# Attention on one core: the product of probabilities and values issued in two bursts of half a slot's columns

## The diff under test

Each slot's values step is cut at column 256 of the slot: a piece that crosses it becomes two. The first half is issued where the whole step was, the second behind the next query entry. A semaphore that counted slots now counts halves, and those who wait for it count twice. First and last bank use are marked by the first and last piece.

```diff
+def parts_of(segs):
+
+    out = []
+    for low in (0, 256):
+        cut = [(block, a + max(low - at, 0), a + min(low + 256 - at, b - a), max(at, low)) for block, a, b, at in placed(segs)]
+        out.append([(block, a, b, at) for block, a, b, at in cut if a < b])
     return out
...
-            def values(v, s, slot, base):
+            def values(v, s, part, slot, base):
 
-                pe.wait_ge(exp_done, NK * v + (s + 1) * PAIRS)
...
+                if part == 0:
+                    pe.wait_ge(exp_done, NK * v + (s + 1) * PAIRS)
...
-                for n, (kb, a, b, at) in enumerate(segs):
+                pieces = parts_of(KEY_SLOTS[s])[part]
...
+                for n, (kb, a, b, at) in enumerate(pieces):
                     h = a // 512
                     for j in range(GH):
                         mm = nc.tensor.matmul(out_bank[h][32 * j:32 * j + VW, a - h * 512:b - h * 512], v_unit[slot][:, kb, j % GV, :],
...
                 mm.then_inc(pv_done, 1)
...
                         done = step - 1 - VALUES_AFTER
-                        if done >= 0 and done % PAIRS == 0:
-                            values(v, done // PAIRS, c % SETS, c * NS)
-                        elif done < 0 and (done + NK) % PAIRS == 0 and before is not HEAD:
-                            values(v - 1, (done + NK) // PAIRS, (c - 1) % SETS, (c - 1) * NS)
+                        if done >= 0:
+                            values(v, done // PAIRS, done % PAIRS, c % SETS, c * NS)
+                        elif before is not HEAD:
+                            values(v - 1, (done + NK) // PAIRS, (done + NK) % PAIRS, (c - 1) % SETS, (c - 1) * NS)
...
-                act.wait_ge(pv_done, NS * v + HALF_DONE[h] + 1)
+                act.wait_ge(pv_done, NK * v + PAIRS * (HALF_DONE[h] + 1))
...
-                        act.wait_ge(pv_done, NS * v + s - PROB_SETS + 1)
+                        act.wait_ge(pv_done, NK * v + PAIRS * (s - PROB_SETS + 1))
```

More of the change, by code:

```diff
@@ L538 @@
 VALUES_AFTER = 2
+HALF_FIRST = [min(s for s, segs in enumerate(KEY_SLOTS) if any(a // 512 == h for _, a, _ in segs)) for h in range(2)]
 HALF_DONE = [max(s for s, segs in enumerate(KEY_SLOTS) if any(a // 512 == h for _, a, _ in segs)) for h in range(2)]
@@ L550, in placed @@
         at += b - a
+    return out
+def parts_of(segs):
[3 more added lines that the diff above has]
+        out.append([(block, a, b, at) for block, a, b, at in cut if a < b])
     return out
@@ L647, in stage @@
                 if not isinstance(u, int) or u >= SETS:
-                    pool.wait_ge(pv_done, NS * (u - SETS + 1))
+                    pool.wait_ge(pv_done, NK * (u - SETS + 1))
                 src = units[:, bass.ds(u, 1), 0:TPB * GV * VW].rearrange("p a (t g e) -> p (a t) g e", t=TPB, g=GV)
@@ L727, in key @@
                 mm.then_inc(k_scores_ready, 1)
-            def values(v, s, slot, base):
-                pe.wait_ge(exp_done, NK * v + (s + 1) * PAIRS)
[L732 to L743, removed]
-                for n, (kb, a, b, at) in enumerate(segs):
+            def values(v, s, part, slot, base):
+                if part == 0:
+                    pe.wait_ge(exp_done, NK * v + (s + 1) * PAIRS)
+                    if s in DIAGONAL:
+                        pe.wait_ge(diagonals_masked, MASKS_TO[-1] * v + MASKS_TO[s])
+                    if s == 0:
+                        pe.wait_ge(v_staged, v + 1)
+                        if first(v):
+                            pe.wait_ge(banks_cleared, 2)
+                        else:
+                            pe.wait_ge(out_copied, 2 * v - 1)
+                    if s == HALF_FIRST[1] and not first(v):
+                        pe.wait_ge(out_copied, 2 * v)
+                pieces = parts_of(KEY_SLOTS[s])[part]
+                last = {a // 512: (i, n) for i, cut in enumerate(parts_of(KEY_SLOTS[s])) for n, (_, a, _, _) in enumerate(cut)}
+                for n, (kb, a, b, at) in enumerate(pieces):
                     h = a // 512
@@ L747, in values @@
                         mm = nc.tensor.matmul(out_bank[h][32 * j:32 * j + VW, a - h * 512:b - h * 512], v_unit[slot][:, kb, j % GV, :],
-                                              probs[(base + s) % PROB_SETS][j // 2][:, j % 2, at:at + b - a], start=(s == half_first[h]),
-                                              stop=(s == HALF_DONE[h] and n + 1 == max(m + 1 for m, g in enumerate(segs) if g[1] // 512 == h)))
+                                              probs[(base + s) % PROB_SETS][j // 2][:, j % 2, at:at + b - a],
+                                              start=(s == HALF_FIRST[h] and part == 0), stop=(s == HALF_DONE[h] and (part, n) == last[h]))
                 mm.then_inc(pv_done, 1)
@@ L797, in _ @@
                 before = order
-            for s in range(NS - 1 - (VALUES_AFTER - 1) // PAIRS, NS):
-                values(UNITS - 1, s, (UNITS - 1) % SETS, (UNITS - 1) * NS)
+            for n in range(NK - 1 - VALUES_AFTER, NK):
+                values(UNITS - 1, n // PAIRS, n % PAIRS, (UNITS - 1) % SETS, (UNITS - 1) * NS)
             freed(pe, UNITS, [], before, 0)
```

## The computation

```python
scores = einsum('bnth,bnsh->bnts', q, k) * (1.0 / sqrt(h))      # h = 16, T = 1024
scores = where(causal, scores, -inf)
attn = softmax(scores, axis=-1)
out = einsum('bnts,bnsh->bnth', attn, v)
```

## Baseline

| what | value |
|---|---|
| median time | 1956.5 us |
| profiled execution, its own time | 1955.44 us |
| span of its trace | 1953.7 us |
| busy over the span: PE, DVE, ACT, POOL | 1723.3, 1301.4, 902.3, 478.6 us |
| 220 to 400 us (180 us): PE, DVE, ACT, POOL | 159.69, 147.97, 116.19, 42.26 us |
| granted TensorE clock in that stretch | 1.00 |
| exponentials (L820) between 220 and 590 us | 236, mean 1025 ns |
| values matmuls (L747), all | 3072, 305.2 us busy |
| starts of successive values bursts | 404.67, 407.99, 411.02, 414.34, 417.37, 420.39 us |
| query entry with two masked diagonals, start, then its values burst | 413.62, 414.34 us |

### One profiled run, no edit

One profiled execution on the slowest core, in us unless ns is written; L12 is line 12 of the kernel. 1 busy time (PEld: TensorE's weight loads), 2 busy tenths in 40 slices (PEclk: granted clock), 3 DMA queues, 4 the chain that ended last, 5 costly groups with the idle time before them and its releaser, 6 DMA issues. The chain is left out here.

```text
span 1953.7 us, 31136 instructions
## 1 busy us (share of the span) xinstructions
PE 1723.3 (88%) x11648; PEld 962.9 (49%) x11648; DVE 1301.4 (67%) x2152; ACT 902.3 (46%) x1154; POOL 478.6 (24%) x851
## 2 busy tenths in 40 slices
PE   6978888888888899799988888888878589999998
PEld 3544444444434355344444444444434268888886
DVE  5588888888862645455588888888837966545454
ACT  3105666666675433211026666666673243434332
POOL 4312122122121311442311222222225553100000
PEclk9978999999999999899969999999998889999999
DMA  8441223313300000125604355355205232000000
GB/s 315 132 113 28 46 35 51 52 29 51 52 4 1 0 1 1 55 104 129 175 2 59 46 67 65 48 60 68 36 2 170 76 69 55 22 1 22 1 22 22
DMA packets 57875, 111.78 MB, mean 57 GB/s; under 512 B 19687, under 2 KB 20727, under 8 KB 57224
## 3 DMA queue, kind: packets, MB, share of 16 engines
q1 hardware_dynamic: 54104, 98.81, 24.9%
q0 software_dynamic: 2048, 9.51, 1.6%
q10 hardware_dynamic: 1584, 1.57, 0.2%
HBM read 77.36 MB, written 32.51 MB: 56 GB/s over the span
## 5 line engine op out<-in xcount | busy, mean ns | idle before, releaser
L820 ACT ACTIVATE att_probs<-banks 128x1024 f32<-128x1024 f32 x576 | 567.7, 1025 | 371.5 <-PE banks L725 371.5
L862 DVE TENSOR_REDUCE att_chunk_max<-banks 128x2 f32<-128x1024 f32 (+2 forms) x640 | 626.5, 1008 | 124.7 <-PE banks L715 74.4
L705 PE MATMUL banks<-att_k_stack,att_q_stack 48*128 48x512 f32 (+3 forms) x1536 | 318.6, 425 | 103.0 <-ACT att_probs L820 84.4
L662 POOL TENSOR_SCALAR_AFFINE_SELECT att_probs<-att_probs 128x256 f32<-128x256 f32 x512 | 199.8, 408 | 732.5 <-ACT att_probs L820 723.3
L747 PE MATMUL banks<-att_probs,att_v_unit 128*17 128x512 f32 (+3 forms) x3072 | 305.2, 492 | 7.5 <-ACT att_probs L820 3.4
L725 PE MATMUL banks<-att_q_stack,att_k_stack 50*128 50x512 f32 (+3 forms) x1536 | 279.0, 405 | 16.4 <-DVE att_chunk_max L862 13.1
L725 PEld LDWEIGHTS banks<-att_q_stack,att_k_stack 50*128 50x128 f32 x1536 | 129.5, 186 | 234.1 <-issue 102.2
L705 PEld LDWEIGHTS banks<-att_k_stack,att_q_stack 48*128 48x128 f32 x1536 | 153.9, 197 | 180.5 <-ACT att_probs L820 144.6
L439 PE MATMUL banks<-proj_xT,w_front 128*128 128x512 f32 x416 | 187.4, 604 | 5.8 <-ACT proj_xT L234 5.8
L1522 PE MATMUL banks<-ffn_x_high,ffn_w_high 128*128 128x512 f32 (+1 forms) x352 | 139.1, 395 | 2.6 <-DVE ffn_x_low L1582 1.5
L1522 PE MATMUL banks<-ffn_x_low,ffn_w_high 128*128 128x512 f32 (+1 forms) x352 | 137.9, 392 | 0.0
(11 more groups left out here) (145 smaller groups left out, 2281.8 us busy)
## 6 DMA issues: line engine op xcount, KB each, us to landing
att_q_stack<-q_parts SPq DMA_DIRECT2D x192, 128.0 KB, 4.9
q_parts<-proj_parts SPq DMA_DIRECT2D x32, 512.0 KB, 3.3
att_k_stack<-k_parts SPq DMA_DIRECT2D x96, 128.0 KB, 6.3
k_parts<-proj_parts SPq DMA_DIRECT2D x20, 512.0 KB, 2.8
att_k_stack<-k_parts SPq DMA_DIRECT2D x96, 64.0 KB, 4.5
gate_up_room<-in_qweight_gu SPq DMA_DIRECT2D x8, 688.0 KB, 5.5
x<-in_x SPq DMA_DIRECT2D x4, 1024.0 KB, 11.1
out<-x SPq DMA_DIRECT2D x16, 256.0 KB, 2.1
```

The source lines that it names most:

```text
L662: pool.affine_select(out=block, in_=block, compare_op=ALU.is_ge, fill=0.0, base=0, pattern=[[0, 2], [1, P]], channel_multiplier=-1).then_i ...
L705: mm = nc.tensor.matmul(banks[:, e, at:at + b - a], q_stack[slot][rows, p, qt * P:(qt + 1) * P], k_stack[slot][rows, p % KP, a:b], start=T ...
L820: nc.scalar.activation(probs[(c * NS + s) % PROB_SETS][p][:, :, :], ring[(begin + pos) % RING][:, :, :], ACT.Exp, scale=1 / HD ** 0.5).the ...
L862: r = nc.vector.reduce_max(tile[:, 2 * p:2 * p + 2, to:to + 1], banks[:, :, at:at + b - a], AX.X)
```

## Measured

| | before | changed |
|---|---|---|
| median | 1956.07 us (1953.22 to 1958.85, 4 runs) | 1896.43 us (1895.18 to 1903.59, 4 runs) |
| span of the trace | 1953.7 us | 1895.9 us |
| steady attention unit, turn to turn | 28.82 us | 26.58 us |

The account below looks back on a forecast made before the run. It took the TensorE-ScalarE circle as the bound before and TensorE's own work after, near 27.2 us a unit instead of 28.2; 0.9 us saved times 32 units is 29 us, so 1956.5 falls to 1928 us, 8 in 10 between 1890 and 1968.

Parts of the forecast that it names:

- The forecast of a faster kernel through a shorter circle: Attention slots of 3.0 to 3.3 us: half a values burst per turn shortens them by about 0.43, to 2.6 to 2.9.
- TensorE as the new bound: Attention: TensorE's own sum without waits rises from about 2.5 to 2.8 us a slot and bounds the unit near 27.2.
- 0.9 us saved per unit, times 32: Attention stage of both layers, 32 units: 0.9 us saved in each, 29 us in all.
- The unit before: Attention unit before the change: 28.2 us, from 236 exponentials in 370 us, counted as 13.1 units.
- The unit after: Attention unit after the change: 27 us with the turn of the output, TensorE bound near 27.2 us.
- Entering a burst: TensorE, query to values 0.43 us against query to key 0.24: entering a values burst costs about 0.19 us.
- Leaving: TensorE, end of a values burst: about 0.13 us, from 0.99 us against four streams of 0.21.
- "A few tenths" a unit for the output copy: Output copy in attention: the later second half brings it close to its wait, a few tenths a unit.
- Waits and restarts of TensorE after the change: TensorE in attention after the change: its sum of about 2.8 us a slot was taken without waits.
- The way to a slower kernel: Half burst 0.75 us instead of 0.56: unit about 2.3 us longer, near 2030 us; at 0.65, 1975; chance of slower 0.16.

## Looking back

### Why the kernel became faster, and where the prediction missed

**The cause.** An exponential (1.025 us) has to end before the second next query entry may take its banks; behind that query TensorE issued a whole values burst of 0.99 us, and only then the key entry that feeds the next exponential. That circle set the pace, 3.0 to 3.3 us for two exponentials, and TensorE stood waiting in it. With half a burst in each turn the circle is 0.43 us shorter (0.56 us for half a burst instead of 0.99). The steady attention unit fell from 28.82 to 26.58 us, and the kernel from 1956.1 to 1896.4 us. That it is this circle is shown by exponentials of half the columns: the kernel before then takes 1873.75 us and the changed one 1874.24, so the change gains nothing once the exponential is short. The two then stop at different waits, and that their times are equal to 0.5 us is chance in part; but the kernel before fell by 82 us and the changed one by 22. It is not the smaller matmuls (both halves back to back in the old place: 1957.5 us), nor the later place (the whole burst one query entry later: 1978.9 us, longer mainly because the output transposes then share a turn with the whole burst; the other eight slots of a unit take 25.43 us, 25.36 before).

**The forecast of a faster kernel through a shorter circle: right.** The prediction had values bursts, key entries, exponentials and query entries tied in a circle that half a burst makes 0.43 us shorter. The exponential, the query entry, half a burst and the key entry sat where the prediction had them, and the half burst took the 0.56 us that it counted. The circle alone, 0.43 us in each of nine slots, would have given 3.9 us a unit (an estimate); 2.24 came, as TensorE's own work ends last in many turns: one with two masked diagonals takes 1.51 us, the sum of half a burst, 0.56, a key entry, 0.34, and a query entry, 0.61.

**TensorE as the new bound: right in kind.** The prediction said that TensorE's own work, more than before, would end last after the change. Its matmuls fill 177.8 us of a stretch of 180, 159.7 before, and with the mask matmuls taken out of the changed kernel, which is work of TensorE alone, the time fell to 1858.6 us. It isn't pure: exponentials over half the columns still took 22 us off the changed kernel.

**The size: wrong, 29 us forecast and 60 measured.** The step that failed is "0.9 us saved per unit, times 32", the difference of a unit of 28.2 us before and one of 27.2 after, less a few tenths for the output copy; it was 2.24 us, in 26 full periods, with some tenths at the ends. These terms were mis-sized:

- The unit before was put at 28.2 us, by dividing a stretch that ran into the last unit of the layer, which has only three query entries and takes 21.9. From one output transpose to the next it is 28.82: 0.6 us missing.
- The unit after was put at 27.2 and is 26.58. The prediction's 2.8 us for each of nine slots and the 1.1 us that the output transposes take give 26.3, not 27: the sum was rounded up against the gain, 0.7 us and more.
- Entering a burst was priced at 0.19 us, as a query entry took 0.43 us to the values and 0.24 to a key. But the query entry of the 0.43 had just waited for an exponential. One that streams right behind its key entry needs 0.33 us to the values, so entering costs 0.09 and the rest is the restart. Leaving costs 0.13 as priced: two half bursts apart take 1.12 us, back to back 0.99.
- "A few tenths" a unit for the output copy, which would wait for the later second half: its steady instances don't wait for it in the changed kernel. Even with the whole burst one query entry later, where the copy waits 0.8 us a unit, its slot is less than 0.1 us longer.
- Waits and restarts of TensorE after the change were put at nothing, and are 1.1 us a unit. It is luck that this about cancels the entry priced 0.1 us too high in nine slots.

The balance of a unit, from starts of successive entries in the timelines (bursts, keys, queries with and without masks, the output transposes): TensorE's own work without waits rose from 23.3 us (nine bursts of 0.98, 18 key entries of 0.34, 18 queries 7.2 in all, 1.1 for the transposes) to 25.5 (18 half bursts of 0.56, the same keys, queries 8.1, the transposes 1.2). That is 2.2 us more. Waits and restarts fell from 5.5 to 1.1 us, 4.4 less. The difference is the 2.2 us that were gained.

**The way to a slower kernel, a half burst of 0.65 or 0.75 us because entering and leaving don't shrink with the columns:** it didn't come; a half burst took 0.56. That entry and exit do not shrink with the columns is true, but they are 0.2 us together.

The Trainium skill, "TensorEngine Tiling (Array Packing)", Key Properties, says that changing the tiling mode drains TensorE. The trace agrees as far as a cost goes: keys and queries run as two matmuls on halves of the rows, the values as four on groups of columns, and the passage from one kind to the other costs about 0.09 us in and 0.13 us out. That the cost is a drain no run here shows.

### What to carry to other kernels

When two engines hand banks back and forth in a small ring, look at what the feeding engine issues between the release of a bank and the next feed, and spread long work there evenly over the turns, so that each circle holds only a part. Price it on both sides: the circle shortens by the part moved, and each more burst of another tiling adds its entry and exit to TensorE's own sum. Take the period from one recurring instruction to the next and count full periods; a stretch divided by a count of instructions mixes in the short unit at the end. Check what else stands in the turn that takes the moved work: the whole burst in the turn of the output transposes cost 0.6 us a unit, and made the later place a loss of 23 us. A new wait in another engine's queue is not yet a loss: the copy's 0.8 us lay almost wholly in time that ScalarE would have waited anyway.

### What the runs showed that I had not expected

- Cutting a burst in two costs next to nothing while the halves stay together (16 instructions of 256 columns take 0.99 us, as 8 of 512 do); apart they take 2 times 0.56.
- A query entry held by a wait takes 0.1 us longer up to the next burst (0.43 against 0.33 us), so a short wait that vanishes gives back more than its idle time.
- The limits lie close together: with exponentials over half the columns both kernels stop at units of 26.0 to 26.2 us, and with the masks left out of the changed kernel VectorE is 94% busy (169.31 of 180 us). Of the 0.43 us taken from each of 18 exponentials in a unit, 7.7 us, the kernel before gave back 2.65 and the changed one 0.57.
